# The last stage of a two-layer graph network: gather by fixed indices, TensorE and ScalarE by pairs of tiles, VectorE by blocks of four tiles

**Profile.** The page is one execution under the profiler, slowest core; times in us unless marked ns, Lnnn a source line. Parts: engine busy times, 40 slices in busy tenths (PEclk is TensorE's granted clock), DMA queues, the critical chain, the costliest instruction groups (busy, mean ns, idle before and its releaser), DMA issues. The chain is left out here.

```text
span 3620.2 us, 68843 instructions
## 1 busy us (share of the span) xinstructions
PE 3089.3 (85%) x16716; PEld 2396.1 (66%) x16716; DVE 2484.8 (69%) x6175; ACT 1712.3 (47%) x3945; POOL 2236.4 (62%) x2370
## 2 busy tenths in 40 slices
PE   4878871699999999999969999999884657999998
PEld 2333330588888888888858888888884545666665
DVE  4233336677777777777758888888884556877877
ACT  1222221122222222222238888888884555777777
POOL 7777776434443334443457777777767766766765
PEclk8998885799999999999989999999996678999999
DMA  5444441011111111111134444444447885666665
GB/s 164 157 155 151 156 146 49 27 47 53 47 46 53 53 51 53 53 42 52 50 84 142 147 147 142 150 144 151 143 136 197 227 225 171 204 203 199 209 203 189
DMA packets 266413, 453.88 MB, mean 125 GB/s; under 512 B 57704, under 2 KB 182602, under 8 KB 265974
## 3 DMA queue, kind: packets, MB, share of 16 engines
q1 hardware_dynamic: 193934, 334.36, 28.5%
q0 software_dynamic: 72128, 118.90, 12.4%
q10 hardware_dynamic: 296, 0.00, 0.0%
HBM read 332.66 MB, written 183.59 MB: 143 GB/s over the span
## 5 line engine op out<-in xcount | busy, mean ns | idle before, releaser
L834 DVE SCALAR_TENSOR_TENSOR acc<-bank,beta_cols_sb,acc 128x256 f32<-128x256 f32 x1176 | 506.2, 477 | 266.5 <-PE bank L897 263.0
L895 PE MATMUL bank<-w_hi,hi 128*128 128x512 f32 x1568 | 615.0, 392 | 15.5 <-POOL lo L766 15.5
L897 PE MATMUL bank<-w_hi,lo 128*128 128x512 f32 x1568 | 610.9, 390 | 0.0
L896 PE MATMUL bank<-w_lo,hi 128*128 128x512 f32 x1568 | 610.8, 390 | 0.0
L1453 POOL DMA_INDIRECT gin_e<-gcn_tab,lidx_e x392 | 400.8, 1022 | 180.5 <-issue 94.9
L1069 POOL DMA_INDIRECT gin<-gat_tab,lidx x392 | 395.3, 1008 | 179.6 <-POOL lidx L1065 84.8
L766 POOL TENSOR_TENSOR lo<-dt,hi 128x1024 fp32r<-128x1024 f32 x49 | 117.2, 2392 | 594.3 <-ACT hi L800 581.2
L807 ACT ACTIVATE acc<-bank,beta_cols_sb 128x256 f32<-128x256 f32 x392 | 164.6, 474 | 655.7 <-PE bank L897 641.7
L1474 PE MATMUL bank<-wc,rt_e 128*128 128x256 f32 x1568 | 409.2, 384 | 0.0
L895 PEld LDWEIGHTS bank<-w_hi,hi 128*128 128x128 f32 x1568 | 294.8, 188 | 75.2 <-issue 15.7
L897 PEld LDWEIGHTS bank<-w_hi,lo 128*128 128x128 f32 x1568 | 294.7, 188 | 61.4
(11 more groups left out here) (228 smaller groups left out, 8124.2 us busy)
## 6 DMA issues: line engine op xcount, KB each, us to landing
x_tab<-xo SPq DMA_DIRECT2D x98, 520.0 KB
xin<-in_x SPq DMA_DIRECT2D x98, 512.0 KB, 3.8
x1in<-x_tab SPq DMA_DIRECT2D x98, 512.0 KB
out_x<-xo_e SPq DMA_DIRECT2D x98, 512.0 KB, 2.9
gat_tab<-grow SPq DMA_DIRECT2D x49, 520.0 KB, 3.7
gcn_tab<-trow SPq DMA_DIRECT2D x49, 520.0 KB
diff_t<-d_t SPq DMA_DIRECT2D x49, 512.0 KB, 3.2
dt<-diff_t SPq DMA_DIRECT2D x49, 512.0 KB, 3.9
```

What stands on the lines that cost most here:

```text
L834: nc.vector.scalar_tensor_tensor(acc[:, t % 2, h, :], bank[n][:, h * D:(h + 1) * D], beta_cols_sb[:, 2 * n + h, bass.ds(u, 1)], acc[:, t % ...
L895: nc.tensor.matmul(bank[n][:, :], hi[:, s, a, e], w_hi[:, a, w], start=a == 0, stop=False)
L896: nc.tensor.matmul(bank[n][:, :], hi[:, s, a, e], w_lo[:, a, w], start=False, stop=False)
L897: last = nc.tensor.matmul(bank[n][:, :], lo[:, s, a, e], w_hi[:, a, w], start=False, stop=a == A - 1)
```

**Old kernel.**

| | before |
|---|---|
| median of 3 runs | 3622.36 us (3621.15 to 3624.08) |
| span of the profiled execution | 3620.2 us |
| PE busy from 3100 to 3500 us, in each 100 us | 92.80 to 96.30 us |
| DVE busy, same | 77.07 to 79.46 us |
| ACT busy, same | 70.88 to 74.76 us |
| POOL busy, same | 69.33 to 70.91 us |
| granted TensorE clock, same | 0.98 to 1.00 |
| DVE from 3050 to 3550 us, mean of one: mix, residual add, statistics | 466, 414, 418 ns |
| aggregate, reciprocal, shift | 163, 167, 131 ns |

**Reference program.**

```python
# second layer, in short
x   = h @ Wc
msg = x[row] * norm[:, None]
out = jax.ops.segment_sum(msg, col, num_segments=N) + bc
x   = _layernorm(x_in + out, axis=-1)   # (r - mean) / sqrt(var + 1e-5)
```

**Change tried.** The gather loop of GpSimd is written out for all 98 blocks, so that each gather takes its indices from `last_sb` directly, and the copy to `lidx_e` with its wait falls away. TensorE and ScalarE take two tiles in one unit: four transposes into one bank, one copy of 512 columns, one bias product of 512 columns and four products with `Wc`. The product of a pair comes one turn (of two tiles) after its transposes; before, it came two turns (of one tile) after. `mix` has eight tiles of room and `rt_e` four pairs. VectorE runs through `blocks` in place of `pipeline`: one residual add of 1024 columns over two banks, and all steps by blocks in the order that the last line shows.

```diff
...
-        bank = [ctx.enter_context(nc.psum_tensor(f"bank{i}", [P, 512], FP32)) for i in range(8)]
+        banks = ctx.enter_context(nc.psum_tensor("bank", [P, 8 * 512], FP32))
+        bank = [banks[:, i * 512:(i + 1) * 512] for i in range(8)]
...
-            mix = sb("mix", [P, 4, D], stack=ph)
-            rt = sb("rt_e", [P, 4, A, P], stack=ph)
+            mix = sb("mix", [P, 2, TB, D], stack=ph)
+            rt = sb("rt_e", [P, 4, 2, A, P], stack=ph)
+            bc2 = sb("bc2_e", [3, 2, D], BF16, stack=ph)
             y = sb("y_e", [P, SL, TB, D], stack=ph)
             xo = sb("xo_e", [P, SL, TB, D], stack=ph)
-            st = sb("st_e", [P, 4, 6], stack=ph)
+            st = sb("st_e", [P, 2, TB, 6], stack=ph)
             mv = sb("mv_e", [P, SL, TB, 2], stack=ph)
             rstd = sb("rstd_e", [P, SL, TB], stack=ph)
             shift = sb("shift_e", [P, SL, TB], stack=ph)
+            HALF = TB // 2
+            NP = NB * HALF
+            UP = SL * HALF
...
-                    def gather(b, s, q, last):
-                        hold(pool, e_fill, b + 1, pool_gate)
-                        hold(pool, e_rows[s], 16 * TB * q, pool_gate)
-                        nc.gpsimd.tensor_copy(lidx[:, s, :], last_sb[:, bass.ds(b, 1), :].rearrange("p o t -> p (o t)")
-                                              ).then_inc(e_lidx, 1)
-                        hold(pool, e_lidx, b + 1, pool_gate)
+                    for b in range(NB):
+                        s = b % SL
+                        pool.wait_ge(e_fill, b + 1)
                         for t in range(TB):
                             nc.gpsimd.indirect_dma_start(
                                 out=gin[:, s, t, :], out_offset=None, in_=gcn_tab[:, :],
-                                in_offset=bass.IndirectOffsetOnAxis(ap=lidx[:, s, t:t + 1], axis=0),
+                                in_offset=bass.IndirectOffsetOnAxis(ap=last_sb[:, b, t:t + 1], axis=0),
                                 bounds_check=EP - 1, oob_is_err=False).then_inc(e_rows[s], 16)
-
-                    blocks(pool, SL, [(0, gather)])
...
-                    def transpose(g, r, q):
-                        pe.wait_ge(e_mix, g + 1)
-                        wait_reuse(pe, e_rt_sb, g - 1)
-                        for a in range(A):
-                            last = nc.tensor.transpose(bank[r % 2][:, a * P:(a + 1) * P], mix[:, r % 4, a * P:(a + 1) * P],
-                                                       ident[:, :])
+                    def transpose(u, r, q):
+                        pe.wait_ge(e_mix, 2 * u + 2)
+                        wait_reuse(pe, e_rt_sb, u - 1)
+                        for i in range(2):
+                            for a in range(A):
+                                at = i * D + a * P
+                                last = nc.tensor.transpose(bank[r % 2][:, at:at + P],
+                                                           mix[:, r // HALF % 2, r % HALF * 2 + i, a * P:(a + 1) * P], ident[:, :])
                         last.then_inc(e_rt, 1)
 
-                    def project(g, r, q):
-                        pe.wait_ge(e_rt_sb, g + 1)
-                        wait_reuse(pe, e_y, g - 3)
-                        for a in range(A):
-                            nc.tensor.matmul(bank[2 + r % 4][:, 0:D], rt[:, r % 4, a, :], wc[:, a, :], start=a == 0, stop=False)
-
-                        last = nc.tensor.matmul(bank[2 + r % 4][:, 0:D], ones3[:, :], bc_parts[:, :], start=False, stop=True)
+                    def project(u, r, q):
+                        pe.wait_ge(e_rt_sb, u + 1)
+                        if r % HALF == 0:
+                            wait_reuse(pe, e_y, SL * q + r // HALF - 1)
+                        to = bank[2 + r % 4]
+                        nc.tensor.matmul(to[:, :], ones3[:, :], bc2[:, :, :].rearrange("p i c -> p (i c)"), start=True, stop=False)
+                        for i in range(2):
+                            for a in range(A):
+                                last = nc.tensor.matmul(to[:, i * D:(i + 1) * D], rt[:, r % 4, i, a, :], wc[:, a, :], start=False,
+                                                        stop=i == 1 and a == A - 1)
                         last.then_inc(e_o, 1)
-                    pipeline(pe, NT, U, 2, [(0, transpose), (2, project)])
+                    pe.wait_ge(e_tmpl, 3)
+                    pipeline(pe, NP, UP, 2, [(0, transpose), (1, project)])
...
                     @block.scalar
...
+                    nc.scalar.activation(bc2[:, :, :], bc_parts[:, :].unsqueeze(1).to_broadcast([3, 2, D]), ACT.Copy).then_inc(e_tmpl, 1)
+
+                    def refill_used(u, r, q):
+                        if r % HALF == HALF - 1:
+                            act.wait_ge(e_mix, 2 * u + 2)
+                            refill(r // HALF)
+
+                    def evacuate(u, r, q):
+                        act.wait_ge(e_rt, u + 1)
+                        wait_reuse(act, e_o, u - 3)
+                        nc.scalar.activation(rt[:, r % 4, :, :, :].rearrange("p i a e -> p (i a e)"), bank[r % 2][:, :], ACT.Copy
                                              ).then_inc(e_rt_sb, 1)
 
-                    def std(g, r, q):
-                        if r % TB == TB - 1:
-                            s = r // TB
-                            act.wait_ge(e_agg, g + 1)
+                    def std(u, r, q):
+                        if r % HALF == HALF - 1:
+                            s = r // HALF
+                            act.wait_ge(e_agg, 2 * u + 2)
                             nc.scalar.activation(rstd[:, s, :], mv[:, s, :, 1], ACT.Sqrt, bias=eps_col[:, 0:1]).then_inc(e_std, 1)
 
-                    def finish(g, r, q):
-                        s, t = r // TB, r % TB
-                        if t == 0:
+                    def finish(u, r, q):
+                        s = r // HALF
+                        if r % HALF == 0:
                             act.wait_ge(e_shift, SL * q + s + 1)
                             wait_reuse(act, e_out[s], 16 * q)
-                        nc.scalar.activation(xo[:, s, t, :], y[:, s, t, :], ACT.Identity, bias=shift[:, s, t:t + 1],
-                                             scale=rstd[:, s, t:t + 1]).then_inc(e_fin, 1)
-                    pipeline(act, NT, U, U, [(0, evacuate), (7, std), (1, refill_used), (13, finish)])
+                        for i in range(2):
+                            t = r % HALF * 2 + i
+                            nc.scalar.activation(xo[:, s, t, :], y[:, s, t, :], ACT.Identity, bias=shift[:, s, t:t + 1],
+                                                 scale=rstd[:, s, t:t + 1]).then_inc(e_fin, 1)
+                    pipeline(act, NP, UP, UP, [(3, std), (0, evacuate), (1, refill_used), (5, finish)])
...
-                    def mix_rows(g, r, q):
-                        s, t = r // TB, r % TB
-                        if t == 0:
-                            dve.wait_ge(e_rows[s], 16 * TB * (q + 1))
-                            dve.wait_ge(e_x[s], 16 * (q + 1))
-                        wait_reuse(dve, e_rt, g - 3)
-                        nc.vector.scalar_tensor_tensor(mix[:, r % 4, :], xin[:, s, t, :], gin[:, s, t, D:D + 1],
-                                                       gin[:, s, t, 0:D], ALU.mult, ALU.add).then_inc(e_mix, 1)
-
-                    def add_residual(g, r, q):
-                        s, t = r // TB, r % TB
-                        dve.wait_ge(e_o, g + 1)
-                        if t == 0:
-                            wait_reuse(dve, e_fin, g + TB - U)
-                        nc.vector.tensor_tensor(y[:, s, t, :], xin[:, s, t, :], bank[2 + r % 4][:, 0:D], ALU.add).then_inc(e_y, 1)
-
-                    def stats(g, r, q):
-                        dve.wait_ge(e_y, g + 1)
-                        nc.vector.bn_stats(st[:, r % 4, :], y[:, r // TB, r % TB, :]).then_inc(e_mv, 1)
-
-                    def aggregate(g, r, q):
-                        hold(dve, e_mv, g + 1, dve_gate)
-                        if r % TB == 0:
-                            hold(dve, e_shift, SL * (q - 1) + r // TB + 1, dve_gate)
-                        nc.vector.bn_aggr(mv[:, r // TB, r % TB, :], st[:, r % 4, :]).then_inc(e_agg, 1)
-
-                    def scale(g, r, q):
-                        if r % TB == TB - 1:
-                            s = r // TB
-                            dve.wait_ge(e_std, SL * q + s + 1)
-                            nc.vector.reciprocal(rstd[:, s, :], rstd[:, s, :]).then_inc(e_rstd, 1)
-
-                    def shifts(g, r, q):
-                        if r % TB == TB - 1:
-                            s = r // TB
-                            dve.wait_ge(e_rstd, SL * q + s + 1)
-                            nc.vector.scalar_tensor_tensor(shift[:, s, :], mv[:, s, :, 0], -1.0, rstd[:, s, :],
-                                                           ALU.mult, ALU.mult).then_inc(e_shift, 1)
```

(55 more changed lines are left out.)

**After the run.** Run time went up by 3.3%.

The changed kernel takes 3742.44 us (median of 4 runs, 3740.6 to 3743.74) against 3622.85 us: a ratio of 1.0333 (95% interval 1.032 to 1.0345), so it is 119.6 us slower. The profiled execution has a span of 3739.6 us against 3620.2 us. Up to 2990 us the two traces run alike: VectorE is busy for 2004.46 us of that stretch against 2004.91, GpSimd for 1813.58 against 1813.24. All that differs lies in the last stage.

What follows compares the result with a forecast made beforehand. The prediction took a loop through TensorE and VectorE to bound the last stage: 7.0 us a block against 6.15, 98 x 0.87 = 85 us more, plus possible idle-clock loss. It forecast 3710 us, 3675 to 3748 us 8 times in 10.

Steps and rivals of the forecast that it cites:

- The two old limits: Last stage before the change: GpSimd sets the pace at 6.15 us a block, TensorE comes next at 5.8 us.
- The gain without the loop: Last stage: without index copy and wait, and with one bias product for two tiles, about 0.55 us x 98 = 54 us gained.
- The chain: Last stage: each block pays TensorE's 3.0 us and VectorE's 3.9 to 4.1 us once, 7.0 us against 6.15.
- TensorE's part: Last stage, each block: four transposes 0.54, bias 0.31, eight products 1.92, last one's end and two hand-overs 0.25, together 3.0 us.
- The step that was too small: Last stage: a block takes 7.0 us against 6.15, so 98 x 0.87 = 85 us more.
- The clock: Last stage: some idle-clock loss of TensorE, waiting some 1.4 us in each block, may be added; no size given.
- The strongest rival: Last stage: the loop has unseen slack, TensorE alone sets 5.6 us a block, 3568 us; chance of faster 0.10.

**Why the prediction was right in its direction, and 32 us short.**

**The main cause.** The change closed a loop between TensorE and VectorE. The product of block b-1's second pair stands behind the first transposes of block b, which need two mixes of b. The residual add of b-1 needs that product, and VectorE does add, reciprocal, shifts, statistics and aggregates before it comes to the mixes of b+1. One round takes 7.1 us or more where a block had taken 6.16, and the kernel went from 3622.85 to 3742.44 us. It is shown by moving work in the order while all instructions stay. With only reciprocal and shifts put ahead of the add, the kernel took 3720.4 us, 22 us less. With statistics, aggregates and the small steps put into VectorE's wait ahead of the add, a block later, it took 3545.7 us, 197 us less, although the add still waits behind the newest mixes; with VectorE's whole tail a block later it took 3545.3 us. In these last two ScalarE's square root and last step also moved, two pairs later, to match. The other way to open the loop, TensorE's product ahead of the next transposes, was not run.

**The two old limits.** The prediction said that GpSimd set 6.15 us a block and TensorE 5.8 us next. Both hold: the kernel before with fixed gather indices alone took 3583.9 us, 38 us less, with TensorE busy all the time at 1.44 us a tile. The prediction's 6.15 - 5.8 = 0.35 us a block make 34 us of it; with 4 x 1.44 = 5.76 not rounded up they make 38.

**The gain without the loop.** The prediction put it at 54 us, at 5.6 us a block, and gave 3568 us as the time if the loop were not there. It was mis-sized: a pair takes TensorE 2.68 us, a block 5.36, and the kernels with the loop open took 3545 us. The 0.24 us that stood too much on a block make 98 x 0.24 = 24 us, about the difference between 3568 and 3545. In steady state four transposes measure 0.53 us from start to start and the bias product 0.31, as estimated; the eight products put at 8 x 0.24 = 1.92 us run from 3401.88 to the next transposes at 3403.71, 1.83 us. The prediction's own terms, 0.54 + 0.31 + 1.92 = 2.77 us a pair, made 5.54 a block and not 5.6. That the 0.96 us of four old products held the change to the bias product too is my reading; no run shows it. The 2.68 us are TensorE's own: in the changed kernel, where GpSimd had time to spare, the transposes at 3403.71 are followed by the bias product at 3404.24 and the products at 3404.55, the same 0.53 and 0.31 us.

**The chain.** The prediction made it 7.0 us a block and the loss 85 us. TensorE's part was 3.0 us against 3.03 measured. VectorE's was put at 3.9 to 4.1 us and measured 3.19 + 0.93 = 4.12, since its instructions overlap less than was taken off for it, 0.6 us in all and not 0.84. In sum 7.15 against 7.0.

**The step that was too small** is the time of a block, 7.0 us against a measured mean. From the first residual add to the last (3011.51 to 3729.40 us) there are 97 intervals, 7.40 us on average; before, the index copies from 2996.15 to 3593.27 us gave 6.16. The difference, 97 x 1.24 = 120 us, is the whole loss. Of the missing 0.40 us, some 0.12 is the chain itself, whose three plain intervals in the loop are 7.16, 7.15 and 7.06 us. Two further terms make up the rest:

- The loop's edge. In one block of four, VectorE's mixes start about 0.5 us late with nothing to wait for ("issue"), and the interval is 7.71 us in place of 7.15: 0.14 us a block on average, in the chain, where it can't hide. With the loop opened it does hide: there TensorE has no gap.
- The clock. In 17 of the 97 intervals the time is 0.8 to 1.5 us above its like, 18.5 us together, or 0.19 us a block, and in each of the 17 stands a run of eight products that takes 2.8 us or more in place of 1.99. The prediction named this loss and left it out of the sum.

These are 0.12 + 0.14 + 0.19 = 0.45 us, a little over the missing 0.40, since the first and last intervals, outside the loop, are shorter (6.85 and 4.92 us).

TensorE's timeline of the changed kernel across such a place:

```profile
3235.63 0.65 PE L1466 MATMUL bank<-ident,mix 128*128 128x128 f32 x4 [2.05 <-DVE mix L1531]
3236.21 0.38 PE L1475 MATMUL bank<-bc_e,ones 3*128 3x512 bf16 x1
3236.52 3.28 PE L1478 MATMUL bank<-wc,rt_e 128*128 128x256 f32 x8
3239.60 1.04 PE L1466 MATMUL bank<-ident,mix 128*128 128x128 f32 x4
```

and the busy time by stretch (granted clock third from the end) in the slow product and just after:

```profile
3236.50:3240.00 3.50, 3.50 (x11) 2.79 (x11) 0.06 (x1) 2.35 (x4) 1.03 (x2) 0.58 0.50 196
3240.00:3244.00 4.00, 2.88 (x13) 1.79 (x11) 3.93 (x14) 1.99 (x4) 2.96 (x3) 0.94 0.38 72
```

Eight products take 3.28 us in place of 1.99 at a mean granted clock of 0.58, which is the lower level of 1.2 GHz for most of the stretch. TensorE had been idle for 2.05 us ahead of the transposes at 3235.63. In finer cuts the clock is 1.00 up to 3236.5, 0.50 from 3237.5 to 3239.6 and 1.00 again from 3240.7. In the kernels with the loop open, where TensorE has no idle time from 3100 to 3500 us, the granted clock there is 1.00 throughout. The Trainium skill says on its page "TensorE: Matmul & The Clock Gate", in Part 1 on the HAM clock gate, that the default is the throttled state and activity releases it. The traces agree in so far as, from 3100 to 3500 us, the granted clock falls below 1.00 only in kernels in which TensorE waits for the mixes. A wait alone does not bring it down: the block at 3228.01 also follows a wait, of 1.58 us, and its clock is 1.00.

**Fixed indices in the changed kernel.** With the old gather put back into it, the kernel took 3747.9 us, 5.4 us more and not 38; of the 6.4 us between the two profiled executions 3.5 lie ahead of the last stage. GpSimd's gain had turned into a wait for a free slot, 165.7 us in 67 blocks or 2.5 us a block.

**The strongest rival** in the prediction, that a slack in the loop would leave TensorE as the limit and make the kernel faster, didn't come true. TensorE waited for the mixes in each of 67 blocks, 106.5 us in 500. Another explanation of the loss, that the work in pairs makes TensorE itself slower, fell with the 3545 us of the opened loop, where the pairs run without a gap at a clock of 1.00.

**What to carry to other kernels.**

When a step is given an order by blocks, follow one unit of work round all engines and write down, for each wait, what stands ahead of it in the program of both engines. If the way leads back to a later unit of the first step, the sum along the way is the floor of the round, however idle each engine looks. The lag of a step is there to break such a loop. If an instruction has to wait, put work that nobody waits for ahead of it, and what the other engine waits for right behind it: here that was worth 197 us.

**What was not expected of the hardware.**

- A short idle time can cost twice. With waits of mostly 1.58 us, and 2.05 us in one block of four, 17 of 97 intervals are too long, together 18.5 us, and 10 of the 17 are among those with the longer wait; with the waits 0.16 us shorter (reciprocal and shifts moved ahead of the add) there were 11, together 12.5 us; in the one shown above the product ran at a mean clock of 0.58; the average over 100 us shows only 0.95 to 0.97 in place of 1.00.
- The first intervals of the changed kernel, where the turns are written out ahead of the loop, are 6.85 us; inside the loop they are 7.15. From the start of the aggregates to the next mixes it is 0.27 us outside the loop (3027.80 to 3028.07) and 0.44 inside (3406.75 to 3407.19), and only inside does the chain of waits show pieces of VectorE's sequencer, at the helpers' lines, among the statistics and ahead of the aggregates and the mixes. That the waits on a register's value cost the 0.3 us is my reading; no run isolates it.
- Two small instructions between a long one and its reader cost 0.17 us and not their 0.29, since the reader has to wait for the result anyway: 1.26 us from the add's start to the statistics without them, 1.43 with them. An instruction that does not read the result starts 1.14 us after the add.
